# Expert rows fetched by a slot-to-token table, expert outputs written straight to token rows, shared down products after the experts

**Trace summary.** The page is one execution under the profiler, slowest core; times in us unless marked ns, Lnnn a source line. Parts: engine busy times, 40 slices in busy tenths (PEclk is TensorE's granted clock), DMA queues, the critical chain, the costliest instruction groups (busy, mean ns, idle before and its releaser), DMA issues.

```text
span 629.6 us, 9903 instructions
## 1 busy us (share of the span) xinstructions
PE 525.2 (83%) x3169; PEld 275.9 (44%) x3169; DVE 348.5 (55%) x1040; ACT 305.0 (48%) x510; POOL 199.2 (32%) x348
## 2 busy tenths in 40 slices
PE   7787899999989997995557878999999999979920
PEld 5555233333227645773235542333332384557710
DVE  4687988878206732221667879878770185212223
ACT  3788256666783310341146781766668632113300
POOL 4644022222332263002775430313132141700044
PEclk9899779989999999998788995899999999979975
DMA  9200000303046224112210000003033170241134
GB/s 305 72 2 2 3 0 3 104 3 104 4 138 190 68 77 159 58 52 76 65 33 18 2 1 2 2 3 104 4 104 110 36 203 12 104 145 50 52 102 131
DMA packets 36113, 42.53 MB, mean 68 GB/s; under 512 B 5638, under 2 KB 33145, under 8 KB 36064
## 3 DMA queue, kind: packets, MB, share of 16 engines
q1 hardware_dynamic: 32720, 33.22, 17.2%
q0 software_dynamic: 3072, 8.16, 4.1%
q10 hardware_dynamic: 272, 0.52, 0.2%
HBM read 30.20 MB, written 11.53 MB: 66 GB/s over the span
## 4 chain that ended last, share of the span: by engine, by line
PE 57%; POOL 11%; issue 10%; DVE 10%; ACT 7%; DMA 4%; SPq 0%; POOLq 0%; ACTq 0%; DVEq 0%
PE banks L978 10%; PE banks L938 10%; PE banks L962 9%; PE banks L1203 7%; POOL probs L500 5%; PE banks L1221 4%; ACT probs L595 4%; POOL slots_dram L556 3%; PE banks L989 3%; PE banks L1058 2%; PE banks L1153 2%; PE banks L1027 2%; DVE stage L843 1%; DVE dump L742 1%; PE banks L999 1%
## 5 line engine op out<-in xcount | busy, mean ns | idle before, releaser
L742 DVE CUSTOM_DVE_ANT_0 dump<-banks,mask 128x128 bf16<-128x128 f32 (+3 forms) x256 | 118.4, 485 | 23.8 <-PE banks L938 22.8
L938 PE MATMUL banks<-arena 96*128 96x512 bf16 (+3 forms) x384 | 115.4, 353 | 15.6 <-DVE rowmax_a L746 9.0
L595 ACT ACTIVATE probs<-banks 128x1024 f32<-128x1024 f32 (+3 forms) x128 | 100.8, 841 | 46.5 <-PE banks L962 45.7
L962 PE MATMUL banks<-arena 99*128 99x512 bf16 (+3 forms) x384 | 96.1, 341 | 5.6 <-ACT probs L595 4.2
L746 DVE TENSOR_REDUCE rowmax_a<-banks 128x1 f32<-128x512 f32 x128 | 88.1, 688 | 16.4 <-PE banks L938 15.9
L938 PEld LDWEIGHTS banks<-arena 96*128 96x128 bf16 x384 | 37.5, 100 | 73.6 <-issue 51.4
L500 POOL DMA_INDIRECT probs<-eo_dram,get_at x32 | 32.0, 999 | 110.8 <-DMA eo_dram<-stage 102.3
L487 POOL TENSOR_SCALAR_AFFINE_SELECT probs<-probs 128x256 f32<-128x256 f32 x80 | 32.3, 409 | 101.1 <-ACT probs L595 100.5
L962 PEld LDWEIGHTS banks<-arena 99*128 99x128 bf16 x384 | 28.4, 100 | 77.2 <-ACT probs L595 47.6
L978 PE MATMUL banks<-probs,arena 128*32 128x512 f32 (+3 forms) x512 | 56.7, 515 | 0.3 <-ACT norms L601 0.3
L595 ACT ACTIVATE stage<-banks 128x1024 f32<-128x1024 f32 (+2 forms) x64 | 45.3, 762 | 15.1 <-PE banks L962 15.0
(11 more groups left out here) (113 smaller groups left out, 754.7 us busy)
## 6 DMA issues: line engine op xcount, KB each, us to landing
arena<-wgu_dram SPq DMA_DIRECT2D x32, 352.0 KB
arena<-wdown_dram SPq DMA_DIRECT2D x32, 176.0 KB
probs<-slots_dram SPq DMA_DIRECT2D x8, 512.0 KB, 5.4
eo_dram<-stage SPq DMA_DIRECT2D x32, 128.0 KB, 1.7
slots_dram<-o_tok SPq DMA_DIRECT2D x8, 256.0 KB, 6.2
x_sb<-x_dram SPq DMA_DIRECT2D x8, 128.0 KB, 4.6
out_dram<-x_sb SPq DMA_DIRECT2D x8, 128.0 KB, 1.9
wsgu_sb<-wsgu_dram SPq DMA_DIRECT2D x1, 704.0 KB, 6.1
```

The lines of the kernel that those rows point to most:

```text
L595: nc.scalar.activation(probs(n, pair)[:, :, 0:width], banks[:, pass2_bank(u):pass2_bank(u) + 2, 0:width], ACT.Exp, scale=HD ** -0.5).then_ ...
L742: nc.vector.tensor_tensor_reduce(out=dump[:, n % 2, 0:width], in0=scores, in1=mask[:, HALF - width:HALF], scale=1.0, scalar=NEG, op0=ALU.a ...
L938: nc.tensor.matmul(bank(b)[:, 0:width], heads(0, g * GH + j)[0:SR, t * P:(t + 1) * P], heads(1, g * GH + j)[0:SR, first:first + width], st ...
L962: last = nc.tensor.matmul(bank(pass2_bank(u) + j)[:, 0:width], heads(1, h)[0:SA, kt * P:(kt + 1) * P], heads(0, h)[0:SA, q0:q0 + width], s ...
```

**Starting point.**

| | us |
|---|---|
| median of 3 runs | 629.97 |
| lowest and highest run | 627.85, 631.27 |
| span of the profiled execution | 629.6 |
| TensorE busy in the span | 525.2 (83%) |
| VectorE, ScalarE, GpSimd busy | 348.5, 305.0, 199.2 |

**Task.**

```python
def layer(x, attention, ffn):                       # run twice, first with attention a, then with attention b
    x = x + attention(_layernorm(x))                # 16 heads, rotary embedding, causal softmax, S = 1024, H = 256
    return x + ffn(_layernorm(x))

def _moe_forward(hidden_states, gate_w, w_gate, w_up, w_down, ws_gate, ws_up, ws_down):
    x = hidden_states.reshape(-1, H)                # T = 1024 tokens, H = 256, E = 16, K = 2, CAPACITY = 128
    scores = softmax(einsum('th,eh->te', x, gate_w))
    topk_w, topk_idx = top_k(scores, K)
    flat_idx = topk_idx.reshape(-1)
    order = argsort(flat_idx)
    sorted_e, sorted_t = flat_idx[order], order // K
    counts = bincount(flat_idx, length=E)
    pos = arange(T * K) - (cumsum(counts) - counts)[sorted_e]
    buf = zeros((E, CAPACITY, H)).at[sorted_e, pos].set(x[sorted_t], mode='drop')
    g = silu(einsum('ech,ehi->eci', buf, w_gate))   # I = 176
    u = einsum('ech,ehi->eci', buf, w_up)
    expert_out = einsum('eci,eih->ech', g * u, w_down)
    gathered = expert_out[sorted_e, pos]            # a pos of 128 or more reads the expert's last row
    out_flat = zeros((T * K, H)).at[order].set(gathered)
    y = (out_flat.reshape(T, K, H) * topk_w[..., None]).sum(axis=1)
    sh = (silu(x @ ws_gate) * (x @ ws_up)) @ ws_down
    return y + sh
```

**Modification.** The scatter into slots and the fetches out of them are replaced by reads and writes of memory in token order. A table is built that says for each slot which token row it holds: for each of the 16 pairs of choice and tile, `at_rank` (128 tokens x 128 ranks, one where a token has this rank) is multiplied on TensorE with `feats` (token number and choice, in the columns of the chosen expert); the sum gives for each expert and slot the token row to read (`get_at`) and the row of a 2,048-row array in memory to write (`put_at`; an empty slot points out of bounds and is skipped). GpSimd then fetches an expert's 128 rows with one indirect DMA from a copy of the normalized rows (`xn_dram`), eight experts ahead, and writes the expert's output with another to `y_dram`, one array for each layer, cleared at the start. SyncE reads each tile's two rows with a plain load. A pair beyond capacity, which must get its expert's last row, goes another way: its weight is taken out of `topw` and put into a 16 x 1,024 matrix `spillT`, which is multiplied with the 16 last rows (`ends`) in the PSUM sum of the shared down products. Those products now follow the experts, and VectorE adds them (`shared_add`) just before the combine. The diff, cut:

```diff
-GATHERED = 5
+AHEAD = 8
+FEATS = 3
 PV_LAG = 2
+DOWN_BANKS = [5, 4, 2, 3, 0, 1, 6, 7]
...
             sp.wait_ge(zeros_ready, 1)
-            for n in range(8):
-                sp.dma_start(slots_dram[n * 2 * P:(n + 1) * 2 * P, :].rearrange("(k p) d -> p k d", p=P),
-                             zeros).then_inc(slots_zeroed, 16)
+            for l in range(LAYERS):
+                for n in range(8):
+                    sp.dma_start(y_dram[l][n * 2 * P:(n + 1) * 2 * P, :].rearrange("(k p) d -> p k d", p=P),
+                                 zeros).then_inc(y_zeroed, 16)
...
-                sp.wait_ge(scattered, (l + 1) * TOPK * NT * 16)
-                for n in range(4):
-                    sp.dma_start(slots[:, 4 * n:4 * n + 4, :],
-                                 slots_dram[n * 4 * P:(n + 1) * 4 * P, :].rearrange("(e p) d -> p e d", p=P)
-                                 ).then_inc(slots_loaded[n], 16)
+                for t in range(NT):
+                    sp.wait_ge(xn_ready, (2 * l + 1) * NT + t + 1)
+                    sp.dma_start(xn_dram[t * P:(t + 1) * P, :], xn[:, t, :]).then_inc(xn_stored, 16)
+
                 for e in range(E):
                     sp.wait_ge(eo_ready, l * E + e + 1)
-                    sp.dma_start(eo_dram[e * CAP:(e + 1) * CAP, :], eo[e % 4]).then_inc(eo_stored[e % 4], 16)
+                    sp.dma_start(ends[e:e + 1, :], eo[e % 4][P - 1:P, :]).then_inc(ends_loaded[e % 4], 16)
+
+                for n in range(4):
+                    sp.wait_ge(eo_stored[n], 16 * (l + 1) * E // 4)
+                for t in range(NT):
+                    sp.dma_start(gathered[:, :, t, :], y_dram[l].rearrange("(k t p) d -> t p k d", k=TOPK, p=P)[t]
+                                 ).then_inc(got[t], 16)
             for t in range(NT):
                 sp.wait_ge(layer_done, (LAYERS - 1) * NT + t + 1)
                 sp.dma_start(out[t * P:(t + 1) * P, :], x_sb[:, t, :]).then_inc(out_stored, 16)
...
+            nc.gpsimd.iota(count_i[:, :], pattern=[[1, P]], base=0, channel_multiplier=0)
+            nc.gpsimd.iota(own_i[:, :], pattern=[[0, 1]], base=0, channel_multiplier=1)
+            nc.gpsimd.iota(place_i[:, :, :], pattern=[[0, TOPK], [P, NT]], base=0, channel_multiplier=0)
+            for k in range(TOPK):
+                nc.gpsimd.memset(choice[:, k, :], float(S * (TOPK - k)))
             settle(nc.gpsimd.memset(mask[:, :], 0.0))
+            nc.gpsimd.tensor_copy(count[:, :], count_i[:, :])
+            nc.gpsimd.tensor_copy(own[:, :], own_i[:, :])
+            nc.gpsimd.tensor_copy(place[:, :], place_i[:, :, :].rearrange("p k t -> p (k t)")).then_inc(tables_ready, 1)
...
-            def gather(l, t):
-
-                for k in range(TOPK):
-                    nc.gpsimd.indirect_dma_start(
-                        out=gathered[:, k, t, :], out_offset=None, in_=eo_dram,
-                        in_offset=bass.IndirectOffsetOnAxis(ap=get_at[:, k, t:t + 1], axis=0)
-                    ).then_inc(got[t], 16)
+            def take(l, e):
+
+                nc.gpsimd.indirect_dma_start(
+                    out=slots[:, e, :], out_offset=None, in_=xn_dram,
+                    in_offset=bass.IndirectOffsetOnAxis(ap=get_at[:, e:e + 1], axis=0)
+                ).then_inc(slots_loaded[e], 16)
+
+            def give(l, e):
+
+                pool.wait_ge(eo_ready, l * E + e + 1)
+                nc.gpsimd.indirect_dma_start(
+                    out=y_dram[l], out_offset=bass.IndirectOffsetOnAxis(ap=put_at[:, e:e + 1], axis=0),
+                    in_=eo[e % 4], in_offset=None, bounds_check=TOPK * S - 1, oob_is_err=False
+                ).then_inc(eo_stored[e % 4], 16)
 
             for l in range(LAYERS):
-                if l > 0:
-                    for t in range(2):
-                        gather(l - 1, t)
                 for t in range(3):
-                    if l > 0:
-                        gather(l - 1, t + 2)
                     deviation(2 * l, t)
-                if l > 0:
-                    for t in range(5, GATHERED):
-                        gather(l - 1, t)
...
                         nc.gpsimd.tensor_tensor(to[:, 0:NH, 5, :], rest[:, 0:NH], to[:, 0:NH, 1, :], ALU.subtract)
                         nc.gpsimd.tensor_tensor(to[:, NH:, 2, :], rest[:, NH:], to[:, NH:, 1, :],
                                                 ALU.subtract).then_inc(parts_ready, 1)
-                    if l > 0 and t + GATHERED < NT:
-                        gather(l - 1, t + GATHERED)
                     if t + 3 < NT:
                         deviation(2 * l, t + 3)
 
...
+                pool.wait_ge(rank_known, l + 1)
+                for t in range(NT):
+                    last = nc.gpsimd.tensor_scalar(at_rank[:, 1, t, :], count[:, :], rank[:, 1, t:t + 1], None, ALU.is_equal)
+                last.then_inc(at_rank_pool, 1)
+
                 pool.wait_ge(slots_known, l + 1)
+                pool.wait_ge(xn_stored, 16 * NT * (l + 1))
                 if l == 0:
-                    pool.wait_ge(slots_zeroed, 16 * 8)
-                else:
-                    for n in range(4):
-                        pool.wait_ge(slots_loaded[n], 16 * l)
-                for t in range(NT):
-                    for k in range(TOPK):
-                        nc.gpsimd.indirect_dma_start(
-                            out=slots_dram, out_offset=bass.IndirectOffsetOnAxis(ap=put_at[:, k, t:t + 1], axis=0),
-                            in_=xn[:, t, :], in_offset=None, bounds_check=E * CAP - 1, oob_is_err=False
-                        ).then_inc(scattered, 16)
-
-                for n in range(4):
-                    pool.wait_ge(eo_stored[n], 16 * (l + 1) * E // 4)
-            for t in range(NT):
-                gather(LAYERS - 1, t)
+                    pool.wait_ge(y_zeroed, 16 * 8 * LAYERS)
+                for e in range(AHEAD):
+                    take(l, e)
+                for e in range(E):
+                    give(l, e)
+                    if e + AHEAD < E:
+                        take(l, e + AHEAD)
 
...
                     nc.scalar.activation(silu_s[i % 2][0:mw, :], bank(i % 2)[0:mw, :], ACT.Silu).then_inc(shared_silu, 1)
+                for half in range(2):
+                    act.wait_ge(spillT_done, 2 * l + half + 1)
+                    nc.scalar.copy(spillT[:, half * HALF:(half + 1) * HALF], bank(2 + half)[0:E, :]).then_inc(spillT_ready, 1)
                 for e in range(E + 3):
...
                         nc.scalar.copy(eo[(e - 3) % 4], bank(6 + i % 2)[:, 0:H]).then_inc(eo_ready, 1)
...
                     settle(nc.vector.tensor_tensor(tmp[:, :, :], ranks, hot[:, k], ALU.mult))
-                    settle(nc.vector.tensor_reduce(out=rank[:, k, :], in_=tmp[:, :, :], axis=AX.X, op=ALU.add))
-
-
-                nc.vector.tensor_scalar(slot0[:, :, :], key[:, :, :], -float(CAP), float(E * CAP), ALU.mult, ALU.add)
-                nc.vector.tensor_scalar(slot1[:, :, :], rank[:, :, :], float(CAP), float(4 * E * CAP), ALU.is_ge, ALU.mult)
-                settle(nc.vector.tensor_scalar(slot2[:, :, :], rank[:, :, :], float(CAP - 1), None, ALU.min))
-                nc.vector.tensor_tensor(get_at[:, :, :], slot0[:, :, :], slot2[:, :, :], ALU.add)
-                settle(nc.vector.tensor_tensor(slot1[:, :, :], slot1[:, :, :], rank[:, :, :], ALU.add))
-                nc.vector.tensor_tensor(put_at[:, :, :], slot0[:, :, :], slot1[:, :, :], ALU.add).then_inc(slots_known, 1)
+                    last = nc.vector.tensor_reduce(out=rank[:, k, :], in_=tmp[:, :, :], axis=AX.X, op=ALU.add)
+                    if k + 1 < TOPK:
+                        settle(last)
+                last.then_inc(rank_known, 1)
+
+
+                if l == 0:
+                    dve.wait_ge(tables_ready, 1)
+                picked = hot[:, :, :, :].rearrange("p k t e -> p (k t) e")
+
+                def wide_kt(a):
+                    return a.rearrange("p (n e) -> p n e", e=1).to_broadcast([P, TOPK * NT, E])
+
+                nc.vector.tensor_scalar(feats[:, :, 0, :], picked, own[:, 0:1], None, ALU.mult)
+                nc.vector.tensor_tensor(feats[:, :, 1, :], picked, wide_kt(place[:, :]), ALU.mult)
+                nc.vector.tensor_tensor(feats[:, :, 2, :], picked, wide_kt(choice[:, :, :].rearrange("p k t -> p (k t)")), ALU.mult)
+                dve.wait_ge(rank_known, l + 1)
+                for t in range(NT):
+                    last = nc.vector.tensor_scalar(at_rank[:, 0, t, :], count[:, :], rank[:, 0, t:t + 1], None, ALU.is_equal)
+                last.then_inc(at_rank_dve, 1)
+
+
+                shared_inner(l, 2)
+
+                dve.wait_ge(found_done, l + 1)
+                settle(nc.vector.tensor_copy(found[:, :, :], bank(3)[:, 0:FEATS * E].rearrange("p (f e) -> p f e", e=E)))
+                nc.vector.tensor_tensor(get_at[:, :], found[:, 0, :], found[:, 1, :], ALU.add)
```

(136 more changed lines are left out.)

**Estimate beforehand.** The prediction took a serial path through GpSimd and memory, not the arithmetic, as the bound. Terms: 630 - 24 - 6 - 5 + 1 = 596, maybe one less from a warmer TensorE; forecast 595 us, 8 in 10 between 584 and 609.

**Outcome.** New time over old: 0.9405, so faster.

The changed kernel takes 592.96 us (median of 4 runs, 590.35 to 593.79) against 630.62 us before in the same comparison (627.85 to 632.22). The ratio is 0.9405, 95% interval 0.9373 to 0.9437: about 38 us less. The span of the profiled execution is 591.4 us (629.6 before).

What follows compares the result with a forecast made beforehand.

Steps and rivals of the forecast that it cites:

- Experts start 12 us earlier in each layer, 24 in all: Ahead of each layer's experts: they start once the first fetch lands, at about 545.7 us in the second layer.
- a forecast of some 6: Routing ahead of the experts: the table costs some 6 us, slot numbers at 537.3 us instead of 531.2.
- GpSimd keeps pace beside the experts: During the experts: one fetch and one store, 2.6 us, just match an expert on TensorE, 44 us over 16.
- The risk named in the forecast: During the experts: GpSimd paces them, a fetch and store pair costing 3.3 us, 26 us more over 32 experts.
- its slower case: Whole kernel: GpSimd pacing the experts plus 10 us more lost in routing gives 631 us; slower had chance 0.03.
- "one more" from a warmer TensorE: In the experts: a warmer TensorE may save one more us.
- The end, 6 us saved: After the last expert: store, plain load and eight tiles of shared add and combine, about 22 us for 28.
- The layer boundary, 5 us saved: Between layers: sixteen fetches leave GpSimd's queue; of 9 us extra in the second layer's rope sums, 4 given back.
- Constants at the start, 1 us lost: At the kernel's start: new constants cost 1 us.

**Why the prediction was right, and where its terms were off.**

The prediction said 595 us, between 584 and 609; the kernel took 592.96 us, 0.9405 (0.9373 to 0.9437) of the time before. The main cause is the one it named: ahead of the experts the serial scatter through memory was replaced by fetches that go on while the first experts run, and the products that used to fill the wait were moved to another wait. Experts began 37.1 us or a little more after the first product of the shared expert before and 24.2 after, in both layers.

1. **Experts start 12 us earlier in each layer, 24 in all.** Right: 13.0 and 12.9 us, 25.9 in all. The slot numbers came 5.8 us later against the first shared product, for a forecast of some 6. It needs both halves of the change. With the rows fetched by the table but the shared down products still ahead of the experts they began 35.3 us after the first shared product, and the kernel took 614.23 us; with the down products moved but the scatter kept they began 37.2 us after it, and the kernel took 634.54 us. Each half alone leaves the other's work in the way. And it needs the overlap: with all sixteen fetches ahead of the first expert the start fell back to 38.5 us and the kernel took 623.71 us.

2. **GpSimd keeps pace beside the experts.** Right. The 32 fetches and 32 stores cost 63.4 us of GpSimd (63.7 for the indirect DMAs before), 23.7 us of it within each layer's experts, which took 40.6 us. The risk named in the forecast, that a fetch and a store would take 3.3 us and pace the experts, did not come: they took 0.98 and 1.00 us on average, with 0.3 us between two. The forecast had priced that risk at 26 us over 32 experts; against its own 44 us for 16 experts (2.75 each) 3.3 us would have cost some 18, so its slower case was nearer 623 us than 631. What made sixteen of these DMAs in a row a stretch of 20 us, scattered or fetched, is the 0.94 to 1.34 us that each holds GpSimd, and the 0.3 us between two. The Trainium skill ("DMA: Bandwidth & Descriptors", section "Anatomy of one DMA — SWDGE (gpsimd) path") calls the cost of generating descriptors small and variable. The trace does not show what part of the 0.94 us or more of GpSimd that is, only that the whole is not small when sixteen follow one another. By that section's fit (2.0 us, plus the bytes at 436 GB/s) a batch of 128 KB (128 rows of 1 KB) would take 2.3 us, an estimate; the trace shows medians of 2.4 us from issue to landing for the 32 stores and 2.7 us for the 32 fetches.

3. **The experts themselves, "one more" from a warmer TensorE.** The step was named but mis-sized: 42.3 and 43.5 us became 40.6 in both layers, 4.6 us. TensorE's granted clock, as a share of its full speed, was 0.96 and 0.93 over the experts before, with 0.50 in the first 4.2 us of the second layer's (557.8 to 562.0) after a wait of 3.9 us, and 1.00 throughout after. With filler matmuls in the waits ahead of the experts and nothing else changed the kernel before took 0.9908 of its time (0.9878 to 0.9938), and its experts 40.6 us in each layer. The Trainium skill ("TensorE: Matmul & The Clock Gate", section "Part 1: The HAM clock gate (the "warmup" mystery)") says that the clock takes one of two levels, 1.2 and 2.4 GHz, by how busy TensorE has been; the trace agrees, with 0.50 and 1.00.

4. **The end, 6 us saved.** Right: 28.3 us from the last expert product became 21.4, 6.9 less. The saving is that of the way through memory, an indirect store and plain loads in place of a store and sixteen fetches: with the shared down products put back ahead of the experts the end took 21.2 us, and with the scatter and the sixteen fetches kept but the down products moved it took 28.3. Store, load and eight tiles of add and combine took nearly the sum of the forecast (7.4 us to the first combine, then 11.8), and TensorE's shared products (14.4 us) finished just in time, 0.32 us late for the fifth tile.

5. **The layer boundary, 5 us saved.** This step failed: from the last expert product to the second layer's last rope sum 70.0 us became 68.5, so 1.5 saved. Before the change the eight rope sums (GpSimd's sums for the rotary embedding) took 9 us longer from first to last in the second layer than in the first, and the forecast gave back 4 of these for the combines that stay and for the shared products. After the change they took 46.0 us, against 40.6 in the first layer. The difference of 5.4 goes with the five combines that still stand between VectorE's rope products, 7.0 us of VectorE (ten instructions, median 0.49 us, but up to 1.37 us beside a rope sum on GpSimd); no run takes them out, so that part is argued. What the forecast put at nothing is the start: the first rope sum came 2.6 us later after the last expert product than before, because the first transposes wait for four shared adds (VectorE adding the shared down products to the tokens) and the fourth stood behind three combines on VectorE. TensorE's shared products did not set it: with the down products back ahead of the experts the first rope sum came as late, 22.4 us after the last expert product (22.5 with the full change). TensorE idled 1.8 us and restarted at a granted clock of 0.50, as the kernel before did there. With the first four adds ahead of the first combine that idle time went, the clock stayed at 1.00, the last rope sum came 4.4 us sooner and the kernel took 588.54 us, 0.9357 of the time before (0.9332 to 0.9382).

6. **Constants at the start, 1 us lost.** Not resolved: the first shared product of the first layer came 0.4 us later (212.65 against 212.23 us), but the same point came at 208.9 to 212.2 us in three runs without the new constants and at 210.0 to 212.7 us in four with them.

The terms measured are 25.9 + 4.6 + 6.9 + 1.5 - 0.4 = 38.5 us, for 38.2 between the two profiled spans (629.6 and 591.4). The forecast's 35 came close also by luck, because two terms were off in opposite directions: the clock gave 3.6 us more than forecast, the boundary 3.5 less.

**What to carry to other kernels.**

Indirect DMAs issued one after another are a serial stretch on GpSimd, 20 us for sixteen here. They need not become fewer to gain: cut them by consumer, so that the first consumer waits for one and not for all (593 us here, 624 when the first expert waited for all sixteen). When a wait disappears, the work that filled it is suddenly on the path; look for another wait to put it in, or the gain stays behind it (614 us instead of 593 here). If that other wait ends on another engine, look at the order of the work there too: here the last rope sum of the layer boundary came 4.4 us sooner once the adds of the moved products stood first on VectorE. And price TensorE's clock after each wait from the rows that show both levels: 1.7 and 2.9 us came back here when two waits of 4 us went.

**What was not expected of the hardware.**

In the changed kernel a pause of TensorE of 1.8 us at the layer boundary was followed by half clock. Granted clock (third number from the end) in steps of the pause:

```profile
292.40:292.90 0.50, 0.00 (x0) 0.00 (x0) 0.47 (x2) 0.00 (x0) 0.00 (x0) 1.00 0.01 3
292.90:293.30 0.40, 0.00 (x0) 0.00 (x0) 0.36 (x3) 0.00 (x0) 0.00 (x0) 0.61 0.09 18
293.30:293.70 0.40, 0.02 (x1) 0.05 (x1) 0.37 (x2) 0.00 (x0) 0.25 (x2) 0.50 0.10 21
293.70:298.60 4.90, 4.39 (x7) 1.95 (x8) 2.01 (x5) 0.37 (x1) 0.54 (x1) 0.50 0.01 2
```

TensorE had been busy without a break for the 14.4 us before 291.9, the last 2.0 of them with the spill products (16 x 256 elements each); the clock was 1.00 until 292.9, fell within the pause and was still 0.50 at the end of the last stretch, 298.6 us. With the four shared adds ahead of the first combine the transposes followed the same spill products without a pause, and the clock stayed at 1.00. Building the 128 x 128 comparisons of `at_rank` took GpSimd 5.15 us for eight, and VectorE 1.83 us for the same eight.
